# Two-layer attention kernel on eight cores: quad 3's keys and values convolved ahead of quad 2's queries, and five changes of order and place

## The chip, the cores and the metric

The kernel runs on the eight cores of one Trainium2 chip; each core computes two of the sixteen images, and no core talks to another. A core has TensorE (PE: matmuls into PSUM), VectorE (DVE), ScalarE (ACT), GpSimd (POOL) and SyncE (SP), here the only one that issues DMAs. The metric is device time of the slowest core in microseconds, the median of the runs.

## What is computed

`x` is (16, 256, 64, 64) in fp32. Both layers are residual blocks on a group-normalised input.

```python
# layer 0: q softmax over the head dimension, k softmax over positions
qkv = einsum('bchw,oc->bohw', rmsnorm(gn(x)), W_qkv)
context = einsum('bhdn,bhen->bhde', k, v)
out = einsum('bhde,bhdn->bhen', context, q) * SCALE
x = x + rmsnorm(einsum('bchw,oc->bohw', out, W_out) + b_out)
# layer 1: 1x1 projection, plus a 5x5 depthwise conv and 8x8 mixing of it
qkv = conv1x1(gn(x), w_qkv)                       # 768 channels
agg = grouped_mix(depthwise5x5(qkv, w_dw), w_pw)  # 768 channels
t = concat([qkv, agg])            # 64 heads of q, k, v with 8 dims each
q, k = relu(t_q), relu(t_k);  v = pad(t_v, 1.0)
kv = einsum('bhnd,bhne->bhde', k, v)
out = einsum('bhnd,bhde->bhne', q, kv)
out = out[..., :-1] / (out[..., -1:] + 1e-15)
x = x + batchnorm(conv1x1(out, w_proj))
```

## The kernel before

An image has 4096 positions in eight chunks of 512 (`NC` = 8), its 256 channels in two halves of 128 partitions. Everything is ordered by hand: each engine has its own program, and semaphores hold them together, so an instruction that waits holds up all that stands behind it on its engine.

**Start and layer 0.** The image is loaded raw in four pieces of two chunks for each channel half (`raw`). VectorE takes the group statistics chunk by chunk (`stats`, L1007), combines them (`moments`, L1026 to L1030), TensorE averages over groups (`gavg`, L1367), and ScalarE and VectorE make the scale `RS` and the bias `NBI` (L745 to L1044). The loop over chunks computes layer 0's attention (`chunk0`). In its output loop TensorE makes `y` (L1706) and its sum of squares (L1715), GpSimd multiplies one channel half by the inverse norm (L649) and adds it to X (L656), one chunk late; VectorE does the other half (L1327, L1332) and the statistics of the new X three chunks late.

**Layer 1, projection.** With the new scale and bias GpSimd (L584) and VectorE (L1347, chunks 0 and 2) make the normalised chunk in `HB`; ScalarE copies it to fp16 (`high1`, L765), VectorE subtracts to get the low part (`low1`, L1082). `project_first` (L1499) wants the high and low parts of chunks 0 and 1, then those of 2 and 3; after it come the other projections (L1523) and the direct heads' keys and values (L1470, L1480).

**Layer 1, convolutions.** A pair (there are two per image) has twelve convolutions: four quads of heads by three kinds, k (`ty` 0), v (1) and q (2). Convolution n is 120 matmuls (L1605) in two halves, slots 2n and 2n + 1. Its input is fetched by DMA into `CT` (two buffers) and shifted on VectorE (`shifted_rows`, L1093). Its result is evicted from PSUM by ScalarE (k to `OK`, q to `OQ`) or VectorE (v to `OV`). Between the halves stand the steps of the quads, by a table (`slot_steps`): `trans` (transposes, L1547, and their copies to `KTb`, `VTb`, L876 and L1134), `kv` (L1559), `sel` (L1565, with copies and masks `DM` on VectorE, L1145 to L1151), `den` (denominator, L1590; logarithm and exponential on ScalarE, L881 and L883; product with OQ on GpSimd, L684, or on VectorE for the last quad, `scale`, L1177), `p` (L1569; split into `PA`, L1155 and L1157). SP gathers a finished quad from `OQ` to `QA`.

**Layer 1, front and output loop.** The direct heads' q is taken in by GpSimd (`take_q`, L577), `relu_q` (L1065), denominator on TensorE (L1440), inverse on ScalarE (`invert`, L772 and L774), `normal` (L1071), high part on ScalarE (L781), low part on VectorE (`normal_low`, L1076), then the direct matmuls (L1453). The attended chunks from `QA` get a high part on ScalarE (L911) and a low part on VectorE (chunk 0, L1209) or GpSimd (L702), then the output matmuls (L1635), and VectorE adds the result to X (L1222). The output banks are a ring of three: direct matmuls of chunk d wait until chunk d - 3 has been added. The last pair of image 0 has image 1's statistics and first chunks between its own steps. "Front" is the time from the last convolution to the first L1635, "loop" what follows.

## Time and profile before

| | |
|---|---|
| median of 3 runs | 918.6 us (918.15 to 920.41) |
| the profiled execution | 922.0 us, its span 920.2 us on the slowest core |
| the cores | 912.3 to 920.2 us |
| TensorE busy | 764.3 us, 83% of the span |
| VectorE / ScalarE / GpSimd busy | 669.8 / 454.9 / 310.7 us |
| DMA | 82.7 MB, queue busy 34.5% of sixteen engines |

The span runs from the first to the last instruction, and 1.8 us of the timed execution lie around it. Busy shares are averages over stages with different limits, so they say only where to look; a stage's own limit is read from the timeline there, by which wait ended last. The idle time in brackets behind a timeline row is that of the engine just before the row, and the name behind it what ended it. A releaser `issue` means that the profile shows nothing that was waited for. The four pairs follow each other as convolutions, front and loop at 202 to 315, 358 to 482, 643 to 755 and 799 to 913 us.

### The profile page before, as it was taken

Reading aid. Unit: us, or ns where it says so; the run is one execution under the profiler, and the core shown is the slowest. Engines: PE = TensorE matmul, PEld = TensorE weight load, DVE = VectorE, ACT = ScalarE, POOL = GpSimd, SP = SyncE. Lnnn points to the kernel's source line nnn. Section 1 sums busy time; section 2 is a strip of 40 time slices with the busy share of each in tenths; the row PEclk is TensorE's granted clock in tenths of the full one; section 3 lists DMA queues with packets and bytes.
Section 4 is the critical chain, followed back from the end, with each engine's and each line's share of the span. In section 5 each row is a group of like instructions: output and inputs, shape, how many; then the busy total and the mean of one; then the engine's idle time right before and its main releaser. Section 6 shows DMA issues by size and latency. Waiting matters only on the chain.

```text
span 920.2 us, 27176 instructions; the slowest of 8 cores (912.3 to 920.2 us)
## 1 busy us (share of the span) xinstructions
PE 764.3 (83%) x11810; PEld 441.9 (48%) x11810; DVE 669.8 (73%) x1076; ACT 454.9 (49%) x702; POOL 310.7 (34%) x331
## 2 busy tenths in 40 slices
PE   0578793998997999898788879399999799989976
PEld 0256442465444646454355654146544464644444
DVE  4899568767777656788767965877676775677775
ACT  0687593635436343143668739354534644313462
POOL 0669967300144200012368505750012530001342
PEclk9999796999999999999999989699999999999999
DMA  8132440026641013884148000002565201256506
GB/s 253 49 127 59 99 133 0 9 71 144 153 116 48 1 46 83 206 212 126 25 137 252 3 2 0 1 1 68 131 146 135 59 1 28 61 134 156 114 23 183
DMA packets 58149, 82.72 MB, mean 90 GB/s; under 512 B 6832, under 2 KB 35248, under 8 KB 57008
## 3 DMA queue, kind: packets, MB, share of 16 engines
q1 hardware_dynamic: 58032, 80.99, 34.5%
q8 instruction: 94, 1.54, 0.7%
q14 instruction: 23, 0.19, 0.1%
HBM read 31.06 MB, written 13.11 MB: 48 GB/s over the span
## 4 chain that ended last, share of the span: by engine, by line
PE 61%; DVE 19%; issue 8%; ACT 6%; DMA 2%; SPq 2%; POOL 1%; DVEq 0%; ACTq 0%; POOLq 0%
PE PS L1605 17%; PE PS L1523 12%; PE PS L1470 4%; PE PS L1706 4%; PE PS L1635 3%; PE PS L1453 3%; PE PS L1547 3%; PE PS L1715 3%; PE PS L1590 2%; PE PS L1440 2%; DVE CT L1093 2%; PE PS L1480 2%; DVE ST L1007 2%; PE PS L1406 2%; DVE X L1222 1%
## 5 line engine op out<-in xcount | busy, mean ns | idle before, releaser
L1605 PE MATMUL PS<-CT,CW 64*32 64x512 f16 x5760 | 183.6, 388 | 19.4 <-issue 11.5
L684 POOL TENSOR_TENSOR OQ<-OQ,DN 128x512 f32<-128x512 f32 x24 | 35.5, 1478 | 410.3 <-ACT DN L883 410.3
L1093 DVE COPY CT<-CT 32x2176 f16<-32x2176 f16 x192 | 144.4, 752 | 11.4 <-DMA CT<-QKV 5.8
L1605 PEld LDWEIGHTS PS<-CT,CW 64*32 64x32 f16 x5760 | 81.5, 93 | 95.1 <-issue 42.4
L1523 PE MATMUL PS<-XN,W 128*128 128x512 f16 x528 | 115.3, 379 | 4.6 <-DVE QKV L1103 3.6
L1103 DVE SCALAR_TENSOR_TENSOR QKV<-PS,QKV 128x512 f16<-128x512 f32 x96 | 65.3, 690 | 48.5 <-ACT QKV L850 48.5
L850 ACT ACTIVATE QKV<-PS 128x512 f16<-128x512 f32 x96 | 56.9, 598 | 71.6 <-PE PS L1523 67.1
L1523 PEld LDWEIGHTS PS<-XN,W 128*128 128x128 f16 x528 | 51.1, 98 | 68.3 <-DVE QKV L1103 5.1
L1453 PE MATMUL PS<-QS_SPLIT,PD 128*128 128x512 f32 x192 | 53.3, 412 | 18.5 <-DVE X L1222 8.2
L876 ACT ACTIVATE KTb<-PS 128x512 f32<-128x512 f32 x32 | 19.0, 593 | 85.2 <-PE PS L1547 85.2
L1453 PEld LDWEIGHTS PS<-QS_SPLIT,PD 128*128 128x128 f32 x192 | 34.2, 188 | 42.3 <-ACT QS_SPLIT L781 27.3
L1635 PE MATMUL PS<-QS_SPLIT,PA 128*128 128x512 f32 x192 | 51.9, 408 | 2.8 <-DVE QS_SPLIT L1209 1.9
L1222 DVE SCALAR_TENSOR_TENSOR X<-PS,VEC,X 128x512 f32<-128x512 f32 x64 | 45.0, 745 | 12.4 <-PE PS L1635 12.3
L577 POOL TENSOR_TENSOR CT<-QKV 128x512 f32<-128x512 f16 x32 | 37.2, 1179 | 44.0 <-DVE QS_SPLIT L1076 44.0
L1406 PE MATMUL PS<-W,XN 128*128 128x128 f16 x768 | 47.6, 219 | 5.2 <-ACT VTb L718 5.2
L702 POOL TENSOR_TENSOR QS_SPLIT<-QA,QS_SPLIT 128x512 fp32r<-128x512 f32 x28 | 38.8, 1387 | 37.4 <-ACT QS_SPLIT L911 37.4
L1406 PEld LDWEIGHTS PS<-W,XN 128*128 128x128 f16 x768 | 43.8, 98 | 14.2 <-ACT VTb L718 7.7
L859 ACT ACTIVATE KTb<-PS,MX 124x512 f32<-124x512 f32 x36 | 24.7, 687 | 46.2 <-PE PS L1470 46.2
L1635 PEld LDWEIGHTS PS<-QS_SPLIT,PA 128*128 128x128 f32 x192 | 35.6, 188 | 15.7 <-issue 6.8
L1113 DVE TENSOR_SCALAR VTb<-PS,MX 124x512 f32<-124x512 f32 x36 | 27.0, 750 | 20.6 <-PE PS L1470 19.9
L1470 PE MATMUL PS<-I,QKV 128*124 128x128 f16 x576 | 40.1, 223 | 2.0 <-DVE QKV L1103 2.0
L1071 DVE TENSOR_TENSOR CT<-CT 128x512 f32<-128x512 f32 x32 | 29.0, 907 | 15.8 <-ACT CT L774 15.7
(175 smaller groups left out, 1491.9 us busy)
## 6 DMA issues: line engine op xcount, KB each, us to landing
CT<-QKV SPq DMA_DIRECT2D x192, 144.5 KB, 2.7
XN<-in_x SPq DMA_DIRECT2D x16, 512.0 KB, 6.6
...
```

The costliest lines, as they stand in the source:

```text
L577: pool.tensor_tensor(QF[:, c % QRING, :].rearrange("p (b w) -> p b w", w=W), padded(2, 0, HB8 * bh, HB8, t), padded(2, 1, HB8 * bh, HB8, t ...
L702: pool.tensor_tensor(QAS[:, 1, d % 2, :], attended(d), QAS[:, 0, d % 2, :].bitcast(F32), ALU.subtract).then_inc(s_fal, 1)
L850: act.activation(padded(ty, 0, HB8 * bh, HB8, t), PS[:, n % 4, :].rearrange("p (b w) -> p b w", w=W), ACT.Copy, scale=PROJ).then_inc(s_phi, 1)
L1093: V.tensor_copy(CT[to:to + 32, m, :, h, 0:NB * WP], CT[low:low + 32, m, :, h, WP:(NB + 1) * WP]).then_inc(s_cth, 1)
L1103: V.scalar_tensor_tensor(out=padded(ty, 1, HB8 * bh, HB8, t), in0=PS[:, n % 4, :].rearrange("p (b w) -> p b w", w=W), scalar=PROJ, in1=pad ...
L1222: V.scalar_tensor_tensor(out=xs, in0=PS[:, OBANK[d % 3] + k, :].rearrange("p (b w) -> p b w", w=W), scalar=VEC[:, 7, k:k + 1], in1=xs, op0 ...
L1406: last = MM_(PS[:, bank, j * P:(j + 1) * P], XN[:, d, b, k, j * P:(j + 1) * P], W0[:, a, k, o:o + HID], start=(i == 0), stop=(i == 3 * KT ...
L1453: last = MM_(PS[:, OBANK[d % 3] + k, :], PD[:, a, k * P:(k + 1) * P], QNS[:, b, d % 2, :], start=((a, b) == SPLIT[0]), stop=False)
L1470: last = MM_(PS[0:TP, DBANK[u % 2] + ty, j * P:(j + 1) * P], stretch(ty, a, 4 * u + j), I16[:, :], start=(a == 0), stop=(a == 1))
L1523: last = MM_(PS[:, n % 4, :].rearrange("p (c b w) -> p c b w", c=NC // 2, w=W), W1[:, a, k, ty, :], half_rows(b, k, bh, t), start=(i == 0) ...
L1605: last = MM_(PS[32 * g:32 * g + 32, 2 * m + R, :].rearrange("p (b w) -> p b w", w=W), CW[64 * R:64 * R + 64, n % CWR, g % 2, a, dx, :], mv ...
L1635: last = MM_(PS[:, OBANK[e % 3] + k, :], PA[:, a, k * P:(k + 1) * P], QAS[:, b, e % 2, :], start=False, stop=((a, b) == SPLIT[-1]))
```

## The change

1. **Order of the convolutions** (`ORDER`): quad 3's k and v run eighth and ninth (counted from 0), quad 2's q tenth, quad 3's q last. `slot_steps` gets new slots: quad 3's transposes in slots 21 and 22, its `kv` in 23, `sel` in 24; quad 2's denominators in 23 and 24; the take-ins of q from slot 22 on; direct denominator 0 in 23 and 1 in 24. There are 28 slots in place of 30. Quad 3's masks have a place of their own (`DML`).
2. **Places in the front**: the attended parts (`QAH`, `QAL`) lie in the shift buffer, not over `OQ`, and the direct denominators' logarithms in `KTb`. The gather puts channel halves on alternate partitions of `QA`, so that a semaphore stands for a half of the tokens, and attended chunks 0 to 3 wait for that half alone. The constant matrix for `sel` follows this.
3. **Output loop**: VectorE adds chunk c - 3 to X before it makes `normal` of chunk c + 1.
4. **Layer 0's output loop**: GpSimd adds a chunk directly behind its product; statistics lag by two chunks.
5. **First high parts of layer 1**: ScalarE makes those of chunks 0 and 1 from X. VectorE takes chunk 0, low parts 0 and 1, then chunk 2, low parts 2 and 3.
6. **First load**: image 0's last chunk has its own two DMAs and semaphore.

```diff
+ORDER = [(0, 0), (0, 1), (0, 2), (1, 0), (1, 1), (1, 2), (2, 0), (2, 1), (3, 0), (3, 1), (2, 2), (3, 2)]
-SLOTS = 2 * CONVS + 2 * TY
+SLOTS = 2 * CONVS + 4
...
-        QF, FD = (ctf[:, a * C:b * C].rearrange("p (s n) -> p s n", n=C) for a, b in ((0, QRING), (QRING, QRING + 2)))
-        QNS, QAS = split[:, 0, :, :, :], split[:, 1, :, :, :]
+        QF = ctf[:, 0:QRING * C].rearrange("p (s n) -> p s n", n=C)
+        QNS = split[:, 0, :, :, :]
+        QAH, QAL = (qah[:, a * C:(a + 2) * C].rearrange("p (e n) -> p e n", e=2) for a in (5, 7))
+        FD = KTb[:, :, :, :].rearrange("p e j m -> p e (j m)")
+        DML = ctf[:, QRING * C:QRING * C + 2 * P].rearrange("p (e n) -> p e n", e=2)
...
-            late = {0: (12, 10, 14), 1: (12, 10, 14), 2: (10, 9, 11)}
...
+            at = {0: (5, 6, 8, 10, 12, 12, 14), 1: (11, 12, 14, 16, 18, 18, 20), 2: (17, 18, 20, 21, 22, 23, 24),
+                  3: (21, 22, 23, 24, 25, 25, 26)}
...
-            steps += {0: [("q", 0, 0)],
-                      1: [("fd", 0, 0), ("q", 0, 1)],
-                      2: [("fd", 0, 1), ("q", 0, 2), ("norm", 0, 0)],
-                      3: [("norm", 0, 1), ("high", 0, 0), ("scale", last, 0), ("keep", last, 0)],
-                      4: [("high", 0, 1), ("fd", 0, 2), ("rest", 0, 0)],
-                      5: [("scale", last, 1), ("rest", 0, 1), ("q", 0, 3)]}.get(s - 2 * CONVS, [])
+            steps += {-2: [("take", 0, 0), ("q", 0, 0)],
+                      -1: [("take", 0, 1), ("fd", 0, 0)],
+                      0: [("take", 0, 2), ("q", 0, 1), ("fd", 0, 1), ("norm", 0, 0)],
+                      1: [("take", 0, 3), ("high", 0, 0), ("norm", 0, 1)],
+                      2: [("scale", last, 0), ("keep", last, 0), ("high", 0, 1), ("rest", 0, 0)],
+                      3: [("q", 0, 2), ("fd", 0, 2), ("scale", last, 1), ("rest", 0, 1), ("q", 0, 3)]}.get(s - 2 * CONVS, [])
...
-                        sp.dma_start(QA[32 * q + 16 * h:32 * q + 16 * h + 16, :, ch * C:(ch + 1) * C],
-                                     OQ[64 * ch:64 * ch + 64, q % 2, h * C:(h + 1) * C]).then_inc(s_qa[h][q % 2], 16)
+                        sp.dma_start(QA[32 * q + h:32 * q + 32:2, :, ch * C:(ch + 1) * C],
+                                     OQ[64 * ch:64 * ch + 64, q % 2, h * C:(h + 1) * C]).then_inc(s_qa[ch][q % 2], 16)
...
-                        if ty == 2 and q >= 2:
-                            gather(pp, q - 2)
+                        if (q, ty) == (2, 2):
+                            output_weights(pp, pair, QUADS - 1)
+                        if n in (8, 11):
+                            gather(pp, (8, 11).index(n))
...
-                for c in range(NC + 1):
+                for c in range(NC):
...
-                    d = c - 1
-                    if d >= 0:
+                        d = c
...
             def high1(img, c):
+                if c < 2:
+                    for k in range(KT):
+                        ins = act.activation(XN[:, c, 0, k, :], X[:, k, c * C:(c + 1) * C], ACT.Identity, scale=RS[:, k:k + 1],
+                                             bias=NBI[:, k:k + 1])
+                    ins.then_inc(s_hi1, 1)
+                    return
...
-                        if d == 0:
-                            for h in range(2):
-                                for m in range(2):
-                                    act.wait_ge(s_qa[h][m], (pp + 1) * (QUADS // 2) * 32)
+                        if d % RB == 0:
+                            for m in range(2):
+                                act.wait_ge(s_qa[d // RB][m], (pp + 1) * (QUADS // 2) * 32)
...
+                if c == NC - 1:
+                    dve.wait_ge(s_rawl, 16 * KT)
...
                 for c in range(2, NC + 3):
-                    if 3 <= c + 1 < NC:
-                        normal(pp, c + 1)
...
                             V.scalar_tensor_tensor(out=xs, in0=PS[:, OBANK[d % 3] + k, :].rearrange("p (b w) -> p b w", w=W),
                                                    scalar=VEC[:, 7, k:k + 1], in1=xs, op0=ALU.mult, op1=ALU.add).then_inc(s_fin, 1)
+                    if 3 <= c + 1 < NC:
+                        normal(pp, c + 1)
...
-                    d = c - 3
+                    d = c - 2
                     if d >= 0:
                         dve.wait_ge(s_x1v, img * NC + d + 1)
...
-                for c in range(NC // 2):
-                    low1(img, c)
+                    for d in (c, c + 1):
+                        low1(img, d)
```

**TensorE around the last convolution.** `L1605` is a convolution, `L1590` a denominator, `L1547` transposes, `L1559` `kv`. Before, from the last convolution's first half on:

```order
L1605 MATMUL PS<-CT,CW 32x512 [waits s_cth,s_ev0,s_cw3]
L1605 MATMUL PS<-CT,CW 32x512 x79
L1590 MATMUL PS<-OQ,DM 128x512 [waits s_dln,s_kvs,s_ev2]
L1547 MATMUL PS<-CO,OK 128x128 [waits s_ak,s_av,s_ev1,s_ev0]
L1547 MATMUL PS<-CO,OK 128x128 x3
L1547 MATMUL PS<-CO,OV 128x128 x4
L1605 MATMUL PS<-CT,CW 32x512 [waits s_cth]
L1605 MATMUL PS<-CT,CW 32x512 x39
L1547 MATMUL PS<-CO,OK 128x128 [waits s_ak,s_av,s_ev1,s_ev0]
```

After, from the same point (L1626 is the convolution now, L1612 a denominator, L1580 `kv`, L1461 the direct denominator):

```order
L1626 MATMUL PS<-CT,CW 32x512 [waits s_cth,s_ev1,s_cw3]
L1626 MATMUL PS<-CT,CW 32x512 x79
L1612 MATMUL PS<-OQ,DM 128x512 [waits s_dln,s_kvs,s_ev2]
L1580 MATMUL PS<-VTb,KTb 32x33 [waits s_pa,s_av,s_ak]
L1580 MATMUL PS<-VTb,KTb 32x33 x15
L1580 MATMUL PS<-VTb,KTb 32x33 [waits s_av,s_ak]
L1580 MATMUL PS<-VTb,KTb 32x33 x15
L1461 MATMUL PS<-CT,DMD 128x512 [waits s_ak,s_qrl]
L1626 MATMUL PS<-CT,CW 32x512 [waits s_cth]
L1626 MATMUL PS<-CT,CW 32x512 x39
L1612 MATMUL PS<-OQ,DM 128x512 [waits s_dln,s_kvs,s_ev2]
```

Quad 3's transposes have gone ahead of this convolution, its `kv` and direct denominator 0 stand between the halves, and quad 2's second denominator has come behind it.

**VectorE at the start of the output loop.** `L1209` is attended chunk 0's low part, `L1071` `normal`, `L1065` `relu_q`, `L1076` `normal_low`, `L1222` the additions to X. Before:

```order
L1209 TENSOR_TENSOR QS_SPLIT<-QA,QS_SPLIT 128x512 [waits s_fah]
L1071 TENSOR_TENSOR CT<-CT 128x512 [waits s_fex]
L1065 TENSOR_SCALAR CT<-CT,MX 128x512 [waits s_qf]
L1076 TENSOR_TENSOR QS_SPLIT<-CT,QS_SPLIT 128x512 [waits s_fqh]
L1071 TENSOR_TENSOR CT<-CT 128x512 [waits s_fex]
L1222 SCALAR_TENSOR_TENSOR X<-PS,VEC,X 128x8x64 [waits s_bias,s_fo]
L1222 SCALAR_TENSOR_TENSOR X<-PS,VEC,X 128x8x64
L1065 TENSOR_SCALAR CT<-CT,MX 128x512 [waits s_qf]
```

After (the same operations are L1229, L1087, L1081, L1092 and L1240):

```order
L1229 TENSOR_TENSOR QAH_SPLIT<-QA,QAH_SPLIT 128x512 [waits s_fah]
L1087 TENSOR_TENSOR CT<-CT,KTb 128x512 [waits s_fex]
L1081 TENSOR_SCALAR CT<-CT,MX 128x512 [waits s_qf]
L1092 TENSOR_TENSOR QS_SPLIT<-CT,QS_SPLIT 128x512 [waits s_fqh]
L1240 SCALAR_TENSOR_TENSOR X<-PS,VEC,X 128x8x64 [waits s_bias,s_fo]
L1240 SCALAR_TENSOR_TENSOR X<-PS,VEC,X 128x8x64
L1087 TENSOR_TENSOR CT<-CT,KTb 128x512 [waits s_fex]
L1081 TENSOR_SCALAR CT<-CT,MX 128x512 [waits s_qf]
```

The two additions have changed places with the product behind the low part.

## Rows read from the trace of the kernel before

**Rows 1.** The page: busy time, share and instructions; then the chain by engine.

```profile
PE 764.3 (83%) x11810; PEld 441.9 (48%) x11810; DVE 669.8 (73%) x1076; ACT 454.9 (49%) x702; POOL 310.7 (34%) x331
...
PE 61%; DVE 19%; issue 8%; ACT 6%; DMA 2%; SPq 2%; POOL 1%; DVEq 0%; ACTq 0%; POOLq 0%
```

**Rows 2.** Busy us by stretch: from:to, length, PE, PEld, DVE, ACT, POOL; clock, DMA.

```profile
139.10:151.10 12.00, 0.62 (x3) 0.50 (x2) 10.24 (x22) 1.91 (x4) 7.04 (x5) 0.60 0.00 1
...
643.00:712.50 69.50, 64.67 (x1822) 33.59 (x1820) 49.53 (x85) 29.54 (x43) 8.31 (x6) 1.00 0.60 137
712.50:730.70 18.20, 13.69 (x122) 7.26 (x115) 13.51 (x24) 12.05 (x19) 9.24 (x9) 1.00 0.30 75
730.70:755.20 24.50, 22.41 (x86) 15.78 (x86) 17.93 (x27) 11.68 (x19) 10.37 (x8) 1.00 0.00 1
```

**Rows 3.** TensorE's timeline, image 1's first pair (start us, us, what, idle before).

```profile
712.56 0.63 PE L1547 MATMUL PS<-CO,OK 128*128 128x128 f32 x4
...
723.34 1.64 PE L1453 MATMUL PS<-QS_SPLIT,PD 128*128 128x512 f32 x6 [1.16 <-ACT QS_SPLIT L781]
...
730.67 1.63 PE L1635 MATMUL PS<-QS_SPLIT,PA 128*128 128x512 f32 x6 [0.44 <-DVE QS_SPLIT L1209]
...
736.87 1.63 PE L1453 MATMUL PS<-QS_SPLIT,PD 128*128 128x512 f32 x6 [1.47 <-DVE X L1222]
...
747.99 1.63 PE L1453 MATMUL PS<-QS_SPLIT,PD 128*128 128x512 f32 x6 [0.62 <-DVE X L1222]
```

**Rows 4.** VectorE in the timeline of the same pair.

```profile
707.89 2.44 DVE L1093 COPY CT<-CT 32x2176 f16<-32x2176 f16 x2
...
723.71 1.54 DVE L1076 TENSOR_TENSOR QS_SPLIT<-CT,QS_SPLIT 128x512 fp32r<-128x512 f32 x1
...
732.92 0.69 DVE L1076 TENSOR_TENSOR QS_SPLIT<-CT,QS_SPLIT 128x512 fp32r<-128x512 f32 x1 [0.30 <-ACT QS_SPLIT L781]
734.58 0.70 DVE L1071 TENSOR_TENSOR CT<-CT 128x512 f32<-128x512 f32 x1 [0.97 <-ACT CT L774]
735.32 1.41 DVE L1222 SCALAR_TENSOR_TENSOR X<-PS,VEC,X 128x512 f32<-128x512 f32 x2
```

**Rows 5.** GpSimd and ScalarE there, around the last convolution and in the front.

```profile
707.98 1.77 POOL L684 TENSOR_TENSOR OQ<-OQ,DN 128x512 f32<-128x512 f32 x1 [5.70 <-ACT DN L883]
...
721.37 0.69 ACT L881 ACTIVATE DN<-PS,CO 128x512 f32<-128x512 f32 x1
...
722.09 0.63 ACT L883 ACTIVATE DN<-DN 128x512 f32<-128x512 f32 x1
...
729.19 1.13 ACT L911 ACTIVATE QS_SPLIT<-QA 128x512 fp32r<-128x512 f32 x2
```

**Rows 6.** All engines at image 0's second layer start; then GpSimd's affine, min/median/max ns.

```profile
139.08 1.27 POOL L649 TENSOR_TENSOR CT<-CT,QA 128x512 f32<-128x512 f32 x1 [0.48 <-ACT QA L756]
...
143.21 2.93 POOL L656 TENSOR_TENSOR X<-CT,X 128x512 f32<-128x512 f32 x2
143.72 3.81 DVE L1007 BATCH_NORM_STATS2 ST<-X 128x6 f32<-128x512 f32 x6
...
154.70 4.36 PEld L1499 LDWEIGHTS PS<-XN,W 128*128 128x128 f16 x24 [5.28 <-issue]
...
L584 POOL TENSOR_SCALAR CT<-X,RS,NBI x12: 767/851/3038, 151.3 to 165.4; 128x512 f32<-128x512 f32 x12
```

**Rows 7.** All engines at the start of the program.

```profile
21.39 2.47 DVE L1007 BATCH_NORM_STATS2 ST<-XN 128x6 f32<-128x512 f32 x4 [1.42 <-DMA XN<-in_x]
23.29 0.08 PEld L1664 LDWEIGHTS PS<-CO,MX 128*1 128x1 f32 x1 [23.29 <-DMA CO<-in_cst]
...
34.64 1.50 ACT L812 ACTIVATE QKV<-XN,NBI,RS 128x512 f32<-128x512 f32 x2
```

**Rows 8.** DMA: landing of the gathers, 690 to 735 us; the weights' issues, median landing.

```profile
DMA to landing us min/median/max: 3.3/3.8/6.0
...
W<-w_split SPq DMA_DIRECT2D x4, 384.0 KB, 7.4
```

More of the change, by code:

```diff
@@ L122, in two_layers @@
         QKV = sb("QKV", [P, TY, RB, 2, NB + 1, WP], F16)
+        with nc.sbuf_tensor("QAH_SPLIT", [P, (QRING + 5) * C], F32R) as qah:
+            pass
         CT = sb("CT", [P, 2, 2, 2, (NB + 1) * WP], F16)
@@ L452, in raw @@
                 cs = slice(j * NC // QR4, (j + 1) * NC // QR4)
+                if (img, j) == (0, QR4 - 1):
+                    cs = slice(cs.start, NC - 1)
                 load(RAW[:, cs, k, :], x_v[img, :, k, cs.start * C:cs.stop * C].rearrange("p (c n) -> p c n", n=C), s_raw[j])
@@ L460, in _ @@
                     raw(0, j, k)
+            for k in range(KT):
+                load(RAW[:, NC - 1, k, :], x_v[0, :, k, (NC - 1) * C:N], s_rawl)
             load(CO[:, :], cst, s_loadc)
@@ L684, in _ @@
                                 pool.tensor_tensor(part, part, DN[:, h, :], ALU.mult).then_inc(s_qd, 1)
-                            if what == "q":
+                            if what == "take":
                                 take_q(pp, h)
@@ L758, in high1 @@
             def high1(img, c):
+                if c < 2:
+                    for k in range(KT):
+                        ins = act.activation(XN[:, c, 0, k, :], X[:, k, c * C:(c + 1) * C], ACT.Identity, scale=RS[:, k:k + 1],
+                                             bias=NBI[:, k:k + 1])
+                    ins.then_inc(s_hi1, 1)
+                    return
                 if c in BY_DVE:
@@ L841, in _ @@
                 rstd(img * 2 + 2)
+                act.wait_ge(s_gn, img * 2 + 2)
                 for c in range(NC // 2):
@@ L894, in _ @@
                             if ty == 2 and q >= 2:
-                                for h in range(2):
-                                    act.wait_ge(s_qa[h][q % 2], (pp * (QUADS // 2) + q // 2) * 32)
+                                for half in range(2):
+                                    act.wait_ge(s_qa[half][q % 2], (pp * (QUADS // 2) + q // 2) * 32)
                             act.activation((OK[:, :] if ty == 0 else OQ[:, q % 2, :]).rearrange("p (a b) -> p a b", a=2),
@@ L1320, in _ @@
                 V.tensor_scalar(MM, PS[:, 6, 0:CH], SKR[:, 0:1], D0 ** -0.5, ALU.mult, ALU.mult).then_inc(s_mm, 1)
-                for c in range(1, NC + 3):
+                for c in range(1, NC + 2):
                     d = c - 1
```

58 lines of the change are left out of this document (29 added, 29 removed).

## The prediction

> **What bounds the kernel now.** I read four views in this order. First the page's busy shares and its chain of waits by engine [rows 1]: TensorE is busy 764 of 920 us and carries 61% of the chain, VectorE 19%. So TensorE comes first, but no single engine is full. What can be gained is the time in which it stands. Second, busy time by stretch [rows 2]: in the convolutions of image 1's first pair TensorE is busy 64.7 of 69.5 us. In the stretch from the last convolution to the first output matmul (the "front" below) it is busy 13.7 of 18.2, in the output loop behind it 22.4 of 24.5. At the start of an image's second layer it does 0.6 us of work in 12.0. Third, TensorE's and VectorE's timelines at these places, with what each wait ended on [rows 3 to 6]. Fourth, the start of the program [rows 7]. The convolutions leave little to gain, the fronts some 4.5 us each, the four loops some 2.1 us each, and the two layer starts some 15 us each with almost no TensorE work.
>
> All times below are of the profiled execution: 920.2 us span, 922.0 us as timed, against a median of 918.6. I form the sum on 922.0 and scale it by 918.6 / 922.0.
>
> **The output loop, VectorE's order.** Before, VectorE takes for each chunk first the product `normal` (L1071) of a later chunk and then the two additions of the output to X (L1222). The product waits for ScalarE's exponential 0.97 us [rows 4], and the additions stand behind it; so TensorE's next direct matmuls, which need the bank that the additions empty, wait 1.47 us at 736.87 [rows 3]. The same happens once more, 0.62 us at 747.99 [rows 3]. The order shows the additions put ahead of the product. The output matmuls of chunk 0 start at 730.67 and last 1.63; VectorE is free at 733.6, so the additions end at 735.0 in place of 736.7 (735.32 + 1.41), while TensorE reaches the direct matmuls at 735.4. The wait is gone. The product then starts at about 735.1, half a microsecond late; its chunk is wanted on TensorE at some 739, so that is covered. In the late half of the loop a step is 2 x 1.40 us of TensorE, and VectorE's additions for a chunk (1.40) plus product, reduction and low part (0.69 + 0.47 + 0.69) fit. What is next is TensorE itself. Gain: the 2.1 us that the loop leaves idle [rows 2], of which I take 2.0. Bounds: 1.2 (the first wait less a late product) and 2.1. Four loops: **-8.0** (-4.8 to -8.4).
>
> **The front, with the order of the convolutions.** The quad 3 keys and values are convolved eighth and ninth, quad 2's queries tenth. No TensorE instruction is added or dropped. Quad 3's second transposes (0.99 us on TensorE from 712.56), its four groups of context matmuls (2 x 0.4) and the first direct denominator (0.95) now stand ahead of the last convolution's second half, and one quad-2 denominator (0.95) stands behind it. So T, the end of the last convolution, comes 1.8 us later than before, where it was at 712.5, the bound of two stretches in [rows 2]. What do we get behind T? I walked the engines' new orders with durations from the rows: a denominator 1.05, logarithm and exponential on ScalarE 0.72 apart and 1.35 together, a copy to the high part 0.61, a VectorE product 0.69, a relu 0.47, the two casts of P 0.89 [rows 3 to 5]. TensorE: quad 2's second denominator to T+1.05, the select matmuls to 1.55. VectorE can build its masks from that only by T+2.5 and then the second relu (2.9), on which direct denominator 1 waits (3.0 to 4.05), and the order puts it ahead of quad 3's denominator (to 5.1), as before at T+5.45. ScalarE: direct inverse 1 to 5.45, quad 3's inverse to 6.75; VectorE: scale to 7.5, casts of P to 8.4, low part 0 to 9.05. Direct matmuls 0 start at T+9.15, before at T+10.8. Second inverse of quad 3 to 8.65, its scale to 10.1, low part 1 to some 11.1. Direct matmuls 1 start at 11.6, but denominator 2 stands behind direct matmuls 0 now (10.65 in place of 8.65), so its inverse ends at 13.0, product, high and low part of chunk 2 at 15.1, the inverse of chunk 3 and the two attended copies at 16.2, attended low part at 16.9: first output matmul T+17.0, before T+18.2. Less 1.2 behind T, plus 1.8 ahead of it: **+0.6 a pair, +2.4 in all**. The TensorE idle time in the front stays near 5 us; it is a chain ScalarE - VectorE - TensorE, and it has not become shorter by as much work as moved out. Bounds a pair: -1.5 (a third of the idle time goes after all, since the walk puts no two chains beside each other) and +2.0 (quad 3's copies on VectorE hold up the last convolution by one stretched pair of shifts, 2.44 in place of 1.47 us, [rows 4], and one stretched product, 1.54 in place of 0.69). I take +0.6, as it comes from the walk.
>
> The new memory places (attended parts in the shift buffer, denominators' logarithms in the key buffer, quad 3's masks apart) take waits away and cost nothing: ScalarE's copy of attended chunk 0 need not wait for the second token half. In the trace the copies were issued from 721.6 and landed 3.8 us later, the worst 6.0 [rows 8]; ScalarE got to its copy at 729.2 behind its own work [rows 5]. So this is worth nothing here, and the DMA has in the walk from T+10.1 to T+15.5, 5.4 us. On SP the gathers stay where they were, ahead of nothing that a convolution waits for except as before; one WPA load (0.45 us to issue) is a position earlier.
>
> **Start of the second layer, twice.** GpSimd's addition of chunk 6 lies ahead of that of chunk 7 and behind its own product; the last two end at 146.14, and VectorE's last statistics follow (six, 3.81 us, to 147.5) [rows 6]. Now each addition stands directly behind its product and the statistics lag by two chunks in place of three: the last addition ends at 139.08 + 1.27 + 1.7 + 1.26 + 1.5 = 144.8. VectorE is the later one: 143.8 + 2 x 1.27 = 146.35. The moments start 1.2 us earlier. ScalarE then makes the high parts of chunks 0 and 1 itself from X, four activations at 0.73 us (from the squares, two in 1.50), ready 3.0 us behind the bias (N) in place of 3.6. But TensorE's first 24 matmuls take 4.36 us and then need the high part of chunk 3, at 159.37 = N+8.3 before. That now needs GpSimd's chunk 1, low part 1, VectorE's chunk 2, ScalarE's copies 2 and 3: 3.2 + 1.3 + 1.35 + 1.05 + 1.05 = N+8.0 to 8.2. So the earlier start is given back; I take 0.1. Per image **-1.3**, together -2.6 (bounds 0.8 and 2.2 an image: GpSimd's affine stretched as in its 3.04 us instruction, and the full 0.6 of the earlier start plus 0.4).
>
> **The first load.** The statistics of the last two chunks wait for one landing, start at 21.39 and take 2.47 [rows 7]. With chunk 7 apart, chunk 6 is done meanwhile and half of this, 1.24, goes; the constants land at 23.29, still ahead of their use at 24.0. **-1.2** (0 to -1.3: two more DMAs, 0.5 to 1.0 us to issue each, may land chunk 7 later by as much).
>
> **Sum:** -8.0 + 2.4 - 2.6 - 1.2 = -9.4. 922.0 - 9.4 = 912.6, times 918.6 / 922.0 = 909.2 us.
>
> **A page against the row.** VectorE's low parts (L1082) and GpSimd's affine run at once from 153.7 on, and one affine takes 3.04 us where the median is 0.85 [rows 6]; VectorE's product takes 1.54 beside a GpSimd instruction and 0.69 or 0.70 without [rows 4]. The Trainium skill, "SBUF — State Buffer", § Who interferes with whom, has a VectorE instruction with two SBUF inputs contend with a GpSimd one that reads SBUF, one of them blocked for the whole length of the other. It speaks against moving the take-ins of q into the convolutions; it is rival C, and the trace agrees with it at these places.
>
> **Rivals.**
> B, the front does shorten. For it: 4.5 of its 18.2 us are idle [rows 2], and late parts of my walk put ScalarE's six inverses one behind another with 0.1 us of play. Against: the ordering of direct denominator 1 behind VectorE's masks. If each front gains 1.0 in place of losing 0.6: -9.4 - 6.4 = -15.8, 902.8 us.
> C, contention of the take-ins. They (1.05 to 1.43 us on GpSimd, first at the end of convolution ten) meet the shifts of the last convolution (2.44 in place of 1.47 for two, [rows 4]). If a front pays 1.1 more: -9.4 + 4.4 = -5.0, 913.6 us. Against: GpSimd already ran a product (1.77 us) there [rows 5].
> D, the loop does not gain as the change says: the next limit is ScalarE's inverse, which still has to come before the product, and each addition of the following chunk waits for the product. With 0.6 us a loop: -3.8, 914.8 us. Against: the row at 736.87 ends on L1222, not on ScalarE.
> E, slower. The gathers of the last quad land late: their target partitions are now every second one, and the weights of the next pair (7.4 us to landing, [rows 8]) are on the same engines. It decides from 5.4 us after the scale; above that each microsecond costs four. To turn the sum it takes 5.4 + 9.4 / 4 = 7.8 us, to be slower by 0.3% 8.5; the worst seen is 6.0. At 8.8 us: -9.4 + 13.6 = +4.2, 922.8 us.
>
> **How the numbers follow.** My forecast 0.48, B 0.19, C 0.17, D 0.10, E 0.06. A measurement of this kernel can tell about 0.3%, 2.8 us, from no change, so faster means below 915.8 and slower above 921.4. The forecast, B and C lie clear of the bound, D just inside; half of D and some of C's worse end fall within 0.3%. Faster 0.83, same 0.11, slower 0.06. The range, 902 to 916.5, holds the forecast, B's point, C, D's point, and leaves out E and the far ends of B and D.
>
> **What would show it.** In the profile after: the two VectorE waits in each loop (1.47, 0.62) gone and the loop at 22.4 to 22.7 us; T later by about 1.8 us counted from the tenth convolution's start, the stretch from T to the first output matmul near 17.0; moments 1.2 us sooner behind the last layer-0 matmul, first projections sooner again but the second group at N+8.1; the first moments at about 22.8. Wrong it would be if TensorE waits between the halves of the last convolutions for VectorE's copies, or if the attended copy waits for a DMA.

## The result and the profile after

| | before | after |
|---|---|---|
| median | 919.5 us (4 runs) | 927.9 us (4 runs) |
| ratio after / before | | 1.0081, 95% interval 1.0045 to 1.0117 |
| span, slowest core | 920.2 us | 924.9 us |
| TensorE / VectorE busy | 764.3 / 669.8 us | 771.0 / 684.7 us |

The changed kernel is 0.8% slower, some 7.5 us, where 9.4 us less were predicted. The predicted range ended at 916.5, and a slower kernel had been given a chance of 0.06. Some runs of each kernel were slow as a whole, with one die at a lower clock, and the ratios leave them out. The page after, with the clock line of its second part and the chain by engine:

```profile
PE 771.0 (83%) x11810; PEld 449.5 (49%) x11810; DVE 684.7 (74%) x1076; ACT 455.1 (49%) x706; POOL 311.0 (34%) x331
...
PEclk9999797999998999999899999699999899999999
...
PE 53%; DVE 27%; issue 8%; ACT 6%; SPq 2%; DMA 2%; POOL 1%; DVEq 0%; ACTq 0%; POOLq 0%
```

The chain has moved from TensorE to VectorE: 61% and 19% in [rows 1], 53% and 27% now. No work was added (the same 1,076 VectorE instructions), yet VectorE is busy 14.9 us longer: some instructions have become longer. Nearly all of it is one group, the product `normal` (L1071 before, L1087 after), whose 32 instructions take 1302 ns each in place of 907 (slowest core of each run; behind the bar the busy time and the mean ns of one):

```profile
L1071 DVE TENSOR_TENSOR CT<-CT 128x512 f32<-128x512 f32 x32 | 29.0, 907 | 15.8 <-ACT CT L774 15.7
L1087 DVE TENSOR_TENSOR CT<-CT,KTb 128x512 f32<-128x512 f32 x32 | 41.7, 1302 | 11.5 <-ACT KTb L788 11.5
```

Where the time went shows in a table by stage. It is worked out from the TensorE timelines of all eight cores of both profiled runs: each number is the length of the stage, median of the cores.

| stage | before | after | difference | predicted |
|---|---|---|---|---|
| start to the last output of image 0's layer 0 | 138.5 | 137.65 | -0.85 | -1.2 |
| from there to the moments' matmul, image 0 / 1 | 9.79 / 9.79 | 8.56 / 8.56 | -2.45 | -2.4 |
| moments to first convolution, image 0 | 53.40 | 53.34 | -0.05 | -0.1 |
| convolutions to T, the four pairs | 69.6, 75.6, 69.7, 69.2 | 70.9, 78.1, 70.8, 70.9 | +6.6 | +7.2 |
| front and loop, the four pairs | 42.7, 48.2, 42.7, 42.7 | 44.2, 50.6, 44.0, 43.8 | **+6.2** | **-12.8** |
| the rest (projections; the seam from the last loop of image 0 to image 1's layer 0: 96.4, then 95.0) | | | -2.0 | 0 |

T is the end of a pair's last convolution. The sum is +7.4, which agrees with the ratio. All rows but one came out near the forecast. The miss is in the fronts and the loops, some 19 us, a little of it given back at the seam. The same stretches as in [rows 2], image 1's first pair, then the front and the loop of its second:

```profile
645.45:716.21 70.76, 66.38 (x1901) 35.40 (x1893) 53.44 (x90) 30.40 (x45) 8.52 (x7) 1.00 0.54 131
716.21:735.93 19.72, 14.60 (x43) 7.20 (x43) 11.43 (x20) 11.60 (x19) 8.64 (x8) 0.83 0.25 81
735.93:761.25 25.32, 22.59 (x86) 15.66 (x86) 21.39 (x27) 11.34 (x19) 10.16 (x8) 1.00 0.00 1
...
875.25:892.53 17.28, 11.78 (x42) 5.71 (x43) 12.05 (x20) 11.49 (x19) 8.66 (x8) 1.00 0.18 61
892.53:917.86 25.33, 22.60 (x86) 15.71 (x86) 21.37 (x27) 11.34 (x19) 10.13 (x8) 1.00 0.38 110
```

Two things are to be seen. **The front's length goes with the granted clock:** 17.3 us where it is 1.00, 18.4 to 18.9 where it is 0.91, 19.7 where it is 0.83 (in the pairs other than image 0's second). Before, it was 18.15 and 1.00 on all cores in the three pairs other than image 0's second. After, only 8 of the 32 fronts (8 cores, 4 pairs) keep the full clock; before, 29 did. **The loop** is 25.3 us on all cores in the same three pairs (29.2 in image 0's second, 27.5 before), against 24.55 in [rows 2], and VectorE is busy 21.4 us in it in place of 17.9. TensorE's timeline of the first of these pairs, against [rows 3]:

```profile
719.04 1.84 PE L1461 MATMUL PS<-CT,DMD 128*128 128x512 f32 x2 [1.26 <-DVE CT L1081]
726.56 2.90 PE L1474 MATMUL PS<-QS_SPLIT,PD 128*128 128x512 f32 x6 [2.01 <-ACT QS_SPLIT L795]
...
740.47 1.64 PE L1474 MATMUL PS<-QS_SPLIT,PD 128*128 128x512 f32 x6
...
752.48 1.63 PE L1474 MATMUL PS<-QS_SPLIT,PD 128*128 128x512 f32 x6 [1.30 <-DVE X L1240]
...
756.81 1.63 PE L1474 MATMUL PS<-QS_SPLIT,PD 128*128 128x512 f32 x6 [1.30 <-DVE X L1240]
```

The two waits of [rows 3] on the additions have gone (the direct matmuls at 740.47 start at once), as forecast. Two others stand near the end of the loop, 1.30 us each, and they end on the same additions. In the front the six direct matmuls take 2.90 us where they took 1.64: TensorE is at its lower level of 1.2 GHz there. Image 0's first front, in steps of 2 us (columns as in [rows 2]), shows it:

```profile
278.00:280.00 2.00, 0.20 (x1) 0.23 (x2) 1.90 (x6) 1.53 (x3) 0.27 (x1) 0.75 0.23 81
280.00:282.00 2.00, 2.00 (x5) 1.59 (x6) 2.00 (x3) 0.00 (x0) 0.95 (x1) 0.50 0.15 50
282.00:284.00 2.00, 2.00 (x5) 1.00 (x3) 0.50 (x2) 0.00 (x0) 1.22 (x1) 0.50 0.39 131
```

The clock falls within the first of these stretches, in which TensorE worked 0.20 of 2 us, during its wait of 2.14 us ahead of the direct matmuls. And the late loop, all engines:

```profile
747.76 1.30 POOL L710 TENSOR_TENSOR QAH_SPLIT<-QA,QAH_SPLIT 128x512 fp32r<-128x512 f32 x1 [3.06 <-ACT QAH_SPLIT L925]
747.89 1.73 DVE L1087 TENSOR_TENSOR CT<-CT,KTb 128x512 f32<-128x512 f32 x1
...
749.65 0.63 ACT L795 ACTIVATE QS_SPLIT<-CT 128x512 fp32r<-128x512 f32 x1 [1.97 <-DVE CT L1087]
750.32 0.69 DVE L1092 TENSOR_TENSOR QS_SPLIT<-CT,QS_SPLIT 128x512 fp32r<-128x512 f32 x1 [0.70 <-ACT QS_SPLIT L795]
750.93 1.40 DVE L1240 SCALAR_TENSOR_TENSOR X<-PS,VEC,X 128x512 f32<-128x512 f32 x2
```

The product `normal` (L1087) takes 1.73 us, against 0.70 in [rows 4]. GpSimd's low part (L710) began 0.13 us ahead of it and runs for 1.30. The high part on ScalarE, the low part and the additions on VectorE follow, and the step, from one set of direct matmuls to the next, grows to 4.36 us (748.12 to 752.48); before, it was 3.65. The Trainium skill, "SBUF — State Buffer", § Who interferes with whom, says that a VectorE instruction with two SBUF inputs contends with a GpSimd instruction that reads SBUF; by that rule the 1.73 would be such a case. Before, the product of the same chunk had the same neighbour (L702) and began 0.57 us ahead of it (742.18). The product before it began only 0.15 us ahead and was not held up either; there it is GpSimd that takes longer, 1.70 us:

```profile
737.64 0.69 DVE L1071 TENSOR_TENSOR CT<-CT 128x512 f32<-128x512 f32 x1
737.79 1.70 POOL L702 TENSOR_TENSOR QS_SPLIT<-QA,QS_SPLIT 128x512 fp32r<-128x512 f32 x1 [1.37 <-ACT QS_SPLIT L911]
...
742.18 0.69 DVE L1071 TENSOR_TENSOR CT<-CT 128x512 f32<-128x512 f32 x1 [1.54 <-ACT CT L774]
742.75 1.29 POOL L702 TENSOR_TENSOR QS_SPLIT<-QA,QS_SPLIT 128x512 fp32r<-128x512 f32 x1 [3.27 <-ACT QS_SPLIT L911]
```

### The profile page after: what moved, and what is told of

It is laid out like the page before. It is cut to its first block, busy times and chain, and to the rows that moved or that the text cites. A ratio compares the mean times of both kernels' runs of the same rounds, so it can differ in the third digit from the quotient of the medians.

```text
span 924.9 us, 27194 instructions; the slowest of 8 cores (919.6 to 924.9 us)
## 1 busy us (share of the span) xinstructions
PE 771.0 (83%) x11810; PEld 449.5 (49%) x11810; DVE 684.7 (74%) x1076; ACT 455.1 (49%) x706; POOL 311.0 (34%) x331
## 3 DMA queue, kind: packets, MB, share of 16 engines
q8 instruction: 94, 1.54, 0.7%
## 4 chain that ended last, share of the span: by engine, by line
PE 53%; DVE 27%; issue 8%; ACT 6%; SPq 2%; DMA 2%; POOL 1%; DVEq 0%; ACTq 0%; POOLq 0%
PE PS L1626 12%; PE PS L1544 12%; DVE CT L1113 5%; PE PS L1491 4%; PE PS L1727 4%; PE PS L1474 3%; DVE CT L1087 3%; DVE X L1240 3%; PE PS L1736 3%; PE PS L1426 2%; PE PS L1461 2%; PE PS L1568 2%; PE PS L1612 2%; DVE ST L1021 2%; PE PS L1501 2%
## 5 line engine op out<-in xcount | busy, mean ns | idle before, releaser
L1626 PE MATMUL PS<-CT,CW 64*32 64x512 f16 x5760 | 179.5, 381 | 16.9 <-issue 9.1
L1113 DVE COPY CT<-CT 32x2176 f16<-32x2176 f16 x192 | 149.4, 778 | 8.8 <-DMA CT<-QKV 3.1
L1626 PEld LDWEIGHTS PS<-CT,CW 64*32 64x32 f16 x5760 | 83.3, 92 | 89.0 <-issue 36.8
L1474 PE MATMUL PS<-QS_SPLIT,PD 128*128 128x512 f32 x192 | 60.5, 455 | 23.4 <-DVE X L1240 8.9
L1474 PEld LDWEIGHTS PS<-QS_SPLIT,PD 128*128 128x128 f32 x192 | 38.6, 211 | 49.5 <-issue 28.3
L1656 PE MATMUL PS<-QAH_SPLIT,PA 128*128 128x512 f32 x192 | 53.1, 415 | 4.0 <-POOL QAH_SPLIT L710 2.0
L1240 DVE SCALAR_TENSOR_TENSOR X<-PS,VEC,X 128x512 f32<-128x512 f32 x64 | 44.7, 743 | 11.2 <-PE PS L1656 11.1
L1426 PEld LDWEIGHTS PS<-W,XN 128*128 128x128 f16 x768 | 43.8, 98 | 14.3 <-ACT VTb L726 7.6
L1087 DVE TENSOR_TENSOR CT<-CT,KTb 128x512 f32<-128x512 f32 x32 | 41.7, 1302 | 11.5 <-ACT KTb L788 11.5
L710 POOL TENSOR_TENSOR QAH_SPLIT<-QA,QAH_SPLIT 128x512 fp32r<-128x512 f32 x28 | 38.0, 1362 | 35.9 <-ACT QAH_SPLIT L925 32.8
L1656 PEld LDWEIGHTS PS<-QAH_SPLIT,PA 128*128 128x128 f32 x192 | 35.5, 189 | 17.9 <-issue 8.1
L1133 DVE TENSOR_SCALAR VTb<-PS,MX 124x512 f32<-124x512 f32 x36 | 27.0, 749 | 19.2 <-PE PS L1491 18.4
## 6 DMA issues: line engine op xcount, KB each, us to landing
X<-in_x SPq DMA_DIRECT2D x4, 2048.0 KB, 11.4
```

Source lines behind the costliest of these rows:

```text
L710: pool.tensor_tensor(QAL[:, d % 2, :], attended(d), QAH[:, d % 2, :].bitcast(F32), ALU.subtract).then_inc(s_fal, 1)
L1087: V.tensor_tensor(qf, qf, FD[:, d % 2, :], ALU.mult).then_inc(s_fq, 1)
L1113: V.tensor_copy(CT[to:to + 32, m, :, h, 0:NB * WP], CT[low:low + 32, m, :, h, WP:(NB + 1) * WP]).then_inc(s_cth, 1)
L1240: V.scalar_tensor_tensor(out=xs, in0=PS[:, OBANK[d % 3] + k, :].rearrange("p (b w) -> p b w", w=W), scalar=VEC[:, 7, k:k + 1], in1=xs, op0 ...
L1426: last = MM_(PS[:, bank, j * P:(j + 1) * P], XN[:, d, b, k, j * P:(j + 1) * P], W0[:, a, k, o:o + HID], start=(i == 0), stop=(i == 3 * KT ...
L1474: last = MM_(PS[:, OBANK[d % 3] + k, :], PD[:, a, k * P:(k + 1) * P], QNS[:, b, d % 2, :], start=((a, b) == SPLIT[0]), stop=False)
```

## The experiments

Each ratio is to runs of the kernel before on the same chip, with its 95% interval. Several intervals are wide, so the verdicts rest on the lengths of fronts and loops, which agree between the cores within 0.1 us where the clock is full, except in image 0's second pair, which has the next image's work beside it. "After" is 1.0081 on this scale.

**1. Parts 4 to 6 alone** (first load, layer 0's order, first high parts), on the kernel before.

```diff
-                for c in range(NC + 1):
+                for c in range(NC):
...
+                if c < 2:
+                    for k in range(KT):
+                        ins = act.activation(XN[:, c, 0, k, :], X[:, k, c * C:(c + 1) * C], ACT.Identity, scale=RS[:, k:k + 1],
...
+                if c == NC - 1:
+                    dve.wait_ge(s_rawl, 16 * KT)
```

> The kernel before with parts 4 to 6 of the change alone (first load split, layer 0's order, first high parts of the second layer). Theory, from the trace of after: at the first convolution it is 2.4 us ahead of before, and from the last output of pair 1 to the first convolution of image 1 it takes 157.0 us in place of 160.7, so these parts are worth 2.4 + 3.7 = 6.1 us: 913 us, ratio 0.993, and in the profile the first convolution starts near 199.7. Rival, the prediction's own sizes: 1.2 + 2 x 1.3 = 3.8 us, 915.7. Second rival: what is gained at image 1's start came from the other parts of the change (pair 1 of image 0 ends later, and its tail lies beside the next layer's work), so only 2.4 + 1.3 us remain, 915.9, with the stretch in image 1 at some 159.5.

Ratio 0.9914 (0.9879 to 0.9948). The moments come 8.56 us behind the last output in both images (before 9.79), and the lead is still there, 1.3 us by the medians, at the end of the first pair's convolutions. Layer 0 of image 0 ends at 137.97 (median of the cores; before 138.5). The last output of the program comes 3.1 us earlier in the median core, near the prediction's 3.8. The seam between the images is not shorter (96.7 us; before 96.4), so my 3.7 us for image 1 were wrong and the second rival right. The ratio's point would be 7.9 us; the stages of the trace explain 3 to 4.

**2. Part 3 undone**, all else as changed.

```diff
                 for c in range(2, NC + 3):
+                    if 3 <= c + 1 < NC:
+                        normal(pp, c + 1)
...
-                    if 3 <= c + 1 < NC:
-                        normal(pp, c + 1)
```

> The changed kernel with part 3 undone: VectorE makes `normal` before the additions again. Theory: the new order puts `normal` of chunks 6 and 7 exactly beside GpSimd's low part (1.72 us in place of 0.69), ScalarE's high part, the low part and the next additions follow late, and the loop's step is 4.35 us in place of 3.65. Undone, the loops go from 25.3 to 24.6 us three times and from 29.2 to some 27.5 once: -4 us, 923.9, ratio to after 0.996. Rival: the order is not to blame but the denominators' logarithms in KTb or the attended parts' place; then the loops stay near 25.3 and the time near 927.9. Rival two: the waits of 1.47 and 0.62 us do not come back although the order is undone, 919 or less.

Ratio 1.0056 (1.0034 to 1.0077). The loops are 24.6 us in three pairs and 27.55 in the one with the next image's work, as expected. The waits of 1.44 and 0.62 us are back. By the two ratios the whole is 2.3 us below after where 4 were expected; their intervals overlap, so the time alone doesn't show it. The product beside them, in VectorE's timeline of this run:

```profile
312.40 0.69 DVE L1087 TENSOR_TENSOR CT<-CT,KTb 128x512 f32<-128x512 f32 x1 [1.55 <-ACT KTb L788]
...
316.04 0.69 DVE L1087 TENSOR_TENSOR CT<-CT,KTb 128x512 f32<-128x512 f32 x1 [1.03 <-ACT KTb L788]
```

So the order costs the 0.76 us a loop, not the new places: both products have their logarithms in `KTb` and take 0.69. The fronts are no better than in after (28 of 32 below full clock, 24 there).

**3. TensorE's gaps in the front filled** with matmuls whose result is overwritten.

```diff
+            def filler(bank, count):
+                for _ in range(count):
+                    MM_(PS[:, bank, :], PD[:, 0, 0:P], PD[:, :, :].rearrange("p a n -> p (a n)"), start=True, stop=True)
...
             def denominator(pp, c):
+                if c == 1:
+                    pe.wait_ge(s_av, (pp + 1) * 2 * QUADS)
+                    filler(5, 4)
...
             def direct(pp, d):
+                if d == 0:
+                    filler(0, 7)
```

> The changed kernel with 11 idle-time matmuls of 512 columns added to each front on TensorE (4 ahead of direct denominator 1, 7 ahead of direct matmuls 0, into banks that the next matmul overwrites from the start). Theory: in the changed front TensorE stands 1.3, 0.7 and 2.1 us within 8 us, its granted clock falls to 1.2 GHz in most fronts, and the direct matmuls take 2.90 in place of 1.63; that costs up to 2.4 us a front. With the gaps filled the clock stays at 2.4 GHz, every front takes 17.3 us (20.9 in pair 1), and the slowest core gains some 4 to 6 us: 922 to 924. Rival: the clock falls for a reason that lies elsewhere (load of the whole core, power of the convolutions before); then the fronts stay at 18.5 to 19.7 us and the fillers add up to 0.5 us each: 928 to 930. If the fillers reach past the gaps, each front is later by 0.27 us for each one too many.

Ratio 1.0001 (0.9967 to 1.0035). The slowest core's fronts:

```profile
282.64:299.95 17.31, 14.43 (x56) 7.64 (x54) 10.38 (x20) 11.50 (x19) 9.28 (x8) 1.00 0.33 93
...
723.02:740.32 17.30, 14.44 (x56) 7.64 (x54) 12.06 (x20) 11.51 (x19) 8.31 (x8) 1.00 0.32 93
```

All 24 fronts of the first, third and fourth pair take 17.3 us at clock 1.00, and those of the second 19.5 to 19.9 in place of 20.9 to 22.1. The fillers start nothing later. By the medians, the fronts are 1.6, 1.9, 1.3 and 1.15 us shorter than in after: the low clock cost 5.9 us in the four of them. The last output of the program comes 2.8 us earlier in the median core; the seam between the images takes back 0.4 us, and where the rest goes the stages don't show.

**4. GpSimd's low part shortened.** It makes chunks 3 to 7 on 32 of 512 columns; the rest of the computation is left out.

```diff
+                        part = slice(0, C if d < 3 else 32)
-                        pool.tensor_tensor(QAL[:, d % 2, :], attended(d), QAH[:, d % 2, :].bitcast(F32),
+                        pool.tensor_tensor(QAL[:, d % 2, part], attended(d)[:, part], QAH[:, d % 2, part].bitcast(F32),
```

> The changed kernel, with GpSimd's low part of the attended chunks 3 to 7 made on 32 of 512 columns only (the other 480 columns keep an older chunk's values: this part of the computation is left out). It takes the GpSimd instruction from VectorE's side without moving any order. Theory (the stretched product): `normal` of chunks 6 and 7 takes 0.69 in place of 1.72 us, the step falls from 4.35 to some 3.65, the loop from 25.3 to 23.5 or less, 1.8 us each or more: 919 to 921. Rival (the order itself, additions ahead of the product, makes VectorE's step too long): steps stay at 4.0 to 4.35, the loops at 24.8 or more, 926 or more.

Ratio 0.9984 (0.9938 to 1.0031). The loops are 22.87 us on all cores, and 25.5 in the second pair, 2.45 and 3.7 shorter than in after. GpSimd and VectorE in this run:

```profile
314.05 0.25 POOL L711 TENSOR_TENSOR QAH_SPLIT<-QA,QAH_SPLIT 128x32 fp32r<-128x32 f32 x1 [3.06 <-ACT QAH_SPLIT L926]
314.17 0.68 DVE L1088 TENSOR_TENSOR CT<-CT,KTb 128x512 f32<-128x512 f32 x1
```

The same two instructions meet with the same 0.12 us between them. Only the length of GpSimd's has changed, and the product takes 0.68.

**5. The inverse denominators in PSUM**, with parts 3 to 6 on the kernel before. The product then has one SBUF input. No instruction is moved; the wait for the product two chunks back goes from ScalarE to TensorE.

```diff
-                if c >= 2:
-                    act.wait_ge(s_fq, pp * NC + c - 1)
-                act.activation(FD[:, c % 2, :], PS[:, 4 + c % 2, :], ACT.Ln, bias=const(E_DEN)).then_inc(s_fln, 1)
+                act.activation(PS[:, 4 + c % 2, :], PS[:, 4 + c % 2, :], ACT.Ln, bias=const(E_DEN)).then_inc(s_fln, 1)
...
-                V.tensor_tensor(qf, qf, FD[:, d % 2, :], ALU.mult).then_inc(s_fq, 1)
+                V.tensor_tensor(qf, qf, PS[:, 4 + d % 2, :], ALU.mult).then_inc(s_fq, 1)
...
-                    pe.wait_ge(s_fln, pp * NC + c - 1)
+                    pe.wait_ge(s_fq, pp * NC + c - 1)
```

> The kernel before with parts 3 to 6, and with the inverse direct denominators kept in the PSUM bank in which they are made, not copied to SBUF, so that the product `normal` has only one SBUF input. Theory: what stretches `normal` in the new order is a GpSimd instruction beside a VectorE one with two SBUF inputs; with one of them in PSUM `normal` takes 0.7 to 0.8 us and not 1.72, the loops are 22.9 us three times and 25.5 once (what the run with the short low parts had), the fronts stay at 18.15, and the whole is about 7 us below the kernel with parts 4 to 6 alone (ratio 0.9914): ratio 0.984. Rival: the stretch comes with any VectorE instruction that meets GpSimd, or the low part L1076 (still two SBUF inputs) takes over; then the loops stay at 24.3 to 25.3 and the ratio near 0.991 to 0.996. Rival two: a bank is held until the product is done, so the denominators come late: waits of TensorE at L1440.

Ratio 0.9756 (0.9556 to 0.9957). The slowest core's first front and loop (columns as in [rows 2]):

```profile
269.10:287.11 18.01, 13.62 (x117) 7.22 (x115) 12.69 (x24) 11.80 (x19) 9.17 (x9) 1.00 0.32 76
287.11:309.53 22.42, 22.14 (x86) 15.88 (x86) 18.19 (x27) 11.09 (x19) 9.78 (x8) 1.00 0.00 1
```

The late loop in its timeline:

```profile
298.07 1.27 POOL L706 TENSOR_TENSOR QS_SPLIT<-QA,QS_SPLIT 128x512 fp32r<-128x512 f32 x1 [2.69 <-ACT QS_SPLIT L920]
...
298.26 0.67 DVE L1082 TENSOR_TENSOR CT<-CT,PS 128x512 f32<-128x512 f32 x1
```

The product stands beside a full-length GpSimd instruction that began 0.19 us ahead of it and takes 0.67. TensorE is busy 22.14 of 22.42 us. The fronts stay at 18.0. Image 0's second pair missed its number: its loop is 26.4 to 27.6 us where 25.5 were expected (before 27.5, after 29.2). Neither rival happened in the ordinary loops: the mean relu is 0.82 us and the mean low part 0.80 over the whole run, so some of them are still stretched, but they had room for it, and TensorE does not wait for a bank.

**6. Parts 1 to 6 with both cures** (the fillers of 3 and the PSUM edit of 5).

> The changed kernel with the fillers of the run before and the inverse denominators in PSUM: parts 1 to 6, with both of the losses found so far taken away. Theory: fronts 17.3 and 19.5, loops 22.9 and 25.5, convolutions as in after (1.3 us longer than before in three pairs, 2.7 in the pair with the statistics): against the kernel with parts 3 to 6 and PSUM it is -0.85 x 3 - 1.15 in the fronts and +1.3 x 3 + 2.7 in the convolutions, so +2.9 us, ratio 0.987. Rival: with the clock kept up and the loops free, the new order of convolutions pays after all, ratio 0.984 or less. Rival two: fillers or banks collide, above 0.99.

Ratio 0.9749 (0.9593 to 0.9904). Fronts 17.03 (18.55 in the second pair), loops 22.42 (26.5). Experiments 5 and 6 can't be told apart by their ratios. By the last output of the median core the version with the old order of convolutions is 2.3 us ahead (895.6 against 897.9 us), near the theory's 2.9. The front gains 1.0 us, the convolutions lose more.

**7. Parts 3 to 6**, places and convolutions as before.

> The kernel before with parts 3 to 6, places and convolution order as before. Theory: the additions ahead of the product are slower by themselves, whatever the places: the loops are 25.3 us and 29.2 as in after, against 24.57 and 27.5, so 4 us above the kernel with parts 4 to 6 alone, ratio 0.9957. Rival: the loss in the loops needs the new places too (logarithms in KTb); then the loops are at 24.6 or below and the ratio at 0.9914 or below.

Ratio 0.9971 (0.9865 to 1.0077), too wide for a verdict. In the three ordinary pairs the loops are 25.26 to 25.30 us on all cores, so the loss needs the order alone; the fronts stay at 18.15 and full clock.

**8. Only the second gap filled** (`filler(0, 7)` alone).

> The changed kernel with only the seven idle-time matmuls ahead of direct matmuls 0, the gap of 2.1 us behind the last denominator; the gap of 1.3 us ahead of direct denominator 1 stays. Theory: the longest gap and the little work around it bring the clock down, so these alone keep it up: fronts 17.3 us at clock 1.00 in nearly all cores and pairs, in the pair with the statistics 19.5 to 21. Rival: both gaps count; then some fronts still fall to 0.83 or 0.91 and take 18.5 to 19.7 us.

This run has no ratio. In the profile, 22 of the 24 fronts of the first, third and fourth pair are at clock 1.00 and 17.3 us, and two at 0.91, with 18.4 and 18.5. The long gap ahead of the direct matmuls does nearly all of it.

**9 and 10. Is the order worth anything once the product is free?** Experiment 5 with the old order (9), and experiment 5 again beside it (10).

> The kernel before with parts 4 to 6 and the inverse denominators in PSUM, but VectorE's old order in the loop (product ahead of the additions). It asks whether part 3 has a share in the loop of 22.4 us. Theory: in the old order the product seldom met GpSimd, so PSUM changes little there; the first wait of 1.47 us (additions behind the product, product behind ScalarE) stays, and the loops are at 23.8 to 24.5 us; 6 us above the kernel with parts 3 to 6 and PSUM. Rival: it was PSUM alone, the order is worth nothing, and the loops are at 22.4 to 22.8 here too.

> The kernel before with parts 3 to 6 and the inverse denominators in PSUM once more, beside the others, for a narrower interval. Theory: 0.9855 of before (loops 4 x 2.2 = 8.5 us less, starts some 4 less: 13 us), 906 us. Rival: what parts 4 to 6 and the loop gain is partly given back at the seam between the images, where the first layer of the next image runs beside the loop; then 0.989 and 909.5.

Ratios 0.9949 (0.9915 to 0.9983) and **0.9874 (0.9817 to 0.993)**. The loops are 24.27 us in the one and 22.41 in the other, so with the product out of GpSimd's way the order is worth 1.86 us a loop. TensorE in the old order waits as in [rows 3]:

```profile
743.21 1.63 PE L1468 MATMUL PS<-QS_SPLIT,PD 128*128 128x512 f32 x6 [1.24 <-DVE X L1237]
...
754.25 1.64 PE L1468 MATMUL PS<-QS_SPLIT,PD 128*128 128x512 f32 x6 [0.62 <-DVE X L1237]
```

For experiment 10 the ratio's point is 11.6 us below before, between the theory (13 us) and its rival (10); its interval holds both.

**11. The changed kernel with the PSUM edit alone.**

> The changed kernel with the inverse denominators in PSUM and nothing else. Theory: the loops go from 25.3 and 29.2 to 22.4 and 26.5, 11.5 us less, of which 1.5 is given back at the seam of the images; the fronts keep their low clock (18.4 to 19.7 us) since nothing fills TensorE's gaps: 10 us under after, ratio to before 0.997. Rival: with a product that isn't held up in the front either (1.75 and 1.53 us there at 273.19 and 275.87), the front's gaps become short enough that the clock stays up, fronts at 17.1: then 15 us under after, ratio 0.991.

Ratio 0.9949 (0.9915 to 0.9983), some 12 us under after: the one edit turns the change from 0.8% slower to 0.5% faster. The slowest core's fronts:

```profile
271.16:290.80 19.64, 14.56 (x43) 7.17 (x43) 10.29 (x20) 11.38 (x19) 8.27 (x8) 0.83 0.25 82
...
710.64:727.66 17.02, 11.76 (x42) 5.72 (x43) 10.29 (x20) 11.29 (x19) 8.27 (x8) 1.00 0.29 94
```

Of the 24 fronts of the three ordinary pairs, 11 are at full clock. In after there are 8, and in experiments 2 and 4, whose fronts have the same order, 4 and 6; the count scatters, and the long gap, 2.01 us in place of 2.14, cures nothing reliably. So the rival, all fronts at 17.1, is refuted. The time lies between the two forecasts: by the medians the loops give 11.4 us and the fronts 3.8, and 12.3 of it arrive at the last output.

## Why the prediction was wrong, point by point

**The loop, -8.0 predicted.** This step failed. The prediction said that the additions then fit and "what is next is TensorE itself", with VectorE's product at 0.69 us. Measured are 0.76 us more in each of three loops and 1.7 more in the second pair's, +3.9 in all. The waits it named did go. But the product, moved back behind the additions, falls behind the start of GpSimd's low part and is held up by a microsecond late in the loop (1.73 us), twice. What is next is not TensorE but the chain product, high part, low part, additions. That the hold-up is the cause is shown twice, by shortening GpSimd's instruction (22.87) and by taking one operand out of SBUF (22.41). The size of the gain came out, 1.86 us against the 2.0 of the sum, but only once the product is free, and not by the sum's own reason: VectorE's four instructions of a late step add up to 3.25 us (1.40 + 0.69 + 0.47 + 0.69) and do not fit into TensorE's 2.80 as it said. Rival C had this mechanism and put it at the wrong place, the take-ins in the convolutions. I had listed 1.54 us against 0.69 for such meetings (the row of 1.54 is the low part's, L1076, not the product's) and didn't walk GpSimd through the new loop. The trace of before even held the very case, at the start of the same loop:

```profile
730.40 1.28 POOL L702 TENSOR_TENSOR QS_SPLIT<-QA,QS_SPLIT 128x512 fp32r<-128x512 f32 x1 [0.60 <-ACT QS_SPLIT L911]
730.44 1.78 DVE L1071 TENSOR_TENSOR CT<-CT 128x512 f32<-128x512 f32 x1
```

**The convolutions, +1.8 a pair.** Right in sum: 6.6 against 7.2 us, but unevenly, 1.1 to 1.7 in the ordinary pairs and 2.45 in the second. There the select matmuls wait 1.84 us for VectorE behind a stretched pair of shifts, which was in my bounds, and two statistics of the next image, which were not. TensorE's timeline of after there:

```profile
425.10 0.27 PE L1586 MATMUL PS<-CO,KVM 128*32 128x32 f32 x8 [1.84 <-DVE KS L1161]
```

And VectorE's, just before:

```profile
421.10 2.44 DVE L1113 COPY CT<-CT 32x2176 f16<-32x2176 f16 x2
423.57 1.29 DVE L1021 BATCH_NORM_STATS2 ST<-XN 128x6 f32<-128x512 f32 x2
```

**The front, T+17.0.** The walk was nearly right: T+17.3 where the clock is full. Its step that failed is a silent one: it took every matmul at the durations of the rows before, where the clock of the front was 1.00. With the kv, transposes and a denominator moved ahead of T, less of TensorE's work stands around its waits (1.26, 0.70, 2.14 us), and the clock fell in 24 of 32 fronts, which cost 5.9 us in all by experiment 3. So in place of -1.2 us behind T the fronts gave +0.3 to +0.75, by the medians. No rival named the clock, though the sum moved 1.8 us of TensorE work out of its sparsest stretch.

**Layer starts and first load.** The moments 1.23 us sooner (1.2 predicted) and nothing until the first convolution, in both images: right. The first load gave 0.85 us in after and 0.5 in experiment 1 (median core, at the end of layer 0), not 1.2, and in two of the experiments with it (4 and 9) nothing. On the slowest core VectorE's last eight statistics run without a break now, but they begin 0.7 us later than the first four did before, on the landing of XN, at 18.19 against 17.50:

```profile
18.19 5.09 DVE L1021 BATCH_NORM_STATS2 ST<-XN 128x6 f32<-128x512 f32 x8 [1.68 <-DMA XN<-in_x]
```

**Rival E and the memory places.** The gathers land in 2.6 us (median), faster than the 3.8 of [rows 8]; no attended copy waits for a DMA. Experiments 2 and 7 show that the places cost the loop nothing; no run undoes them alone. Worth nothing as far as is seen, as predicted.

**Open.** At the seam between the images the changed kernel gets back 1.4 us that its slower last loop of image 0 had lost. That the next image's first layer, which runs beside this loop, got on with its work meanwhile would explain it, but experiment 4, where both this loop (25.5) and the seam (94.3) are shorter, doesn't fit, and no run isolates it. Why experiment 1's ratio is below what its stages show is open too.
